# A one-core transformer block with routed experts: VectorE's late table work split over three pairs of tiles, and one weight copy moved into a wait

## The edit

- The w1 copy of tile 2 moves from behind rows_in(2) to the middle of the probabilities' normalization of the last group, ahead of o_norm, which waits for a factor from GpSimd.
- late_places moves from behind add_bias(5) and the w1 copy of tile 9 to behind add_bias(6) and the copy of tile 10. The first half of late_tables (rowtab) follows it there, where the whole of late_tables stood.
- The second half of late_tables (held, exptab, and the increment of tables to 3) becomes late_experts. It is issued after add_bias(8), ahead of the w1 copy of tile 12, the first that reads exptab for a late tile. VectorE's own wait for tables moves there too.
- late_counts keeps its place. TensorE's, SyncE's and GpSimd's programs are unchanged.

```diff
@@ late_tables
                     nc.vector.tensor_copy(rowtab[:, late], rowf[:, n])
+
+                def late_experts():
+                    n, late = slice(0, NLATE), slice(NEARLY, NTILE)
 
                     nc.vector.memset(same[:, 0:1], 0.0)
@@
-                norm_probs(NT - 1, lambda: o_norm(NT - 3))
+
+                def between():
+                    w1_in(2, 2)
+                    o_norm(NT - 3)
+
+                norm_probs(NT - 1, between)
                 rows_in(1, 0, 1)
                 logits(LASTP - 1)
                 o_out(NT - 2)
                 route(LASTP - 1)
                 residual(NT - 1)
                 rows_in(2, 0, 2)
-                w1_in(2, 2)
                 o_norm(NT - 2)
@@
                 for t in range(YB, NEARLY, 2):
-                    if t + 2 == NEARLY:
-                        dve.wait_ge(tables, 3)
                     rows_in(t + 2, (t + 2) // U, (t + 2) % U)
                     rows_in(t + 3, (t + 3) // U, (t + 3) % U, b=6)
                     for v in (t, t + 1):
                         add_bias(v, v // U, v % U)
+                        if v == 8:
+                            late_experts()
+                            dve.wait_ge(tables, 3)
                         w1_in(v + 4, v)
+
                         if v == 4:
                             late_counts()
-                        if v == 5:
+                        if v == 6:
                             late_places()
-                        if v == 6:
                             late_tables()
```

## The computation

```python
h = patches @ tok_W + tok_b                      # class token in front
h = h + attention(layernorm(h))                  # 12 heads, causal
x = layernorm(h)
probs = softmax(x @ gate_w + gate_b)             # 8 experts
topk_probs, topk_idx = top_k(probs, 2); topk_probs /= sum(topk_probs)
hid = gelu(einsum('nc,ech->neh', x, w1) + b1)
expert_out = einsum('neh,ehc->nec', hid, w2) + b2
h = h + sum(topk_probs * expert_out[topk_idx])
```

## Baseline

| | |
|---|---|
| median of 3 | 529.83 us (528.53 to 530.45) |
| the profiled execution, time and span | 531.6 us, 529.9 us |
| granted TensorE clock | 0.996 (mean) |
| busy: TensorE, VectorE, ScalarE, GpSimd | 97%, 62%, 44%, 35% |
| TensorE on the chain that ended last | 94% |
| VectorE, late_counts (first to last operation) | 350.44 to 352.18 us |
| VectorE, late_places | 355.28 to 356.90 us |
| VectorE, late_tables up to the copy to rowtab | 360.42 to 362.71 us |
| VectorE, the rest of late_tables | 362.65 to 363.82 us |
| VectorE, one w1 copy | 0.77 us median, x44 |

### Its profile

The page is one execution under the profiler, slowest core; times in us unless marked ns, Lnnn a source line. Parts: engine busy times, 40 slices in busy tenths (PEclk is TensorE's granted clock), DMA queues, the critical chain, the costliest instruction groups (busy, mean ns, idle before and its releaser), DMA issues.

```text
span 529.9 us, 13692 instructions
## 1 busy us (share of the span) xinstructions
PE 513.4 (97%) x4607; PEld 487.5 (92%) x4608; DVE 327.4 (62%) x1077; ACT 235.6 (44%) x670; POOL 185.1 (35%) x217
## 2 busy tenths in 40 slices
PE   8999999999999999999999999998999999999992
PEld 7999999999999999999999987898999999999992
DVE  2796775766767676778867677677454545353520
ACT  0362253454445445444554445443545454444441
POOL 6332200115142351415234252754335333333333
PEclk9999999999999999999999999999999999999998
DMA  8865077201010110101010741363323423233212
GB/s 318 237 208 163 2 261 99 73 8 35 8 34 13 30 28 21 34 8 34 10 33 23 275 166 27 77 120 51 46 47 46 60 37 49 40 47 42 37 16 30
DMA packets 32876, 38.39 MB, mean 72 GB/s; under 512 B 8922, under 2 KB 28664, under 8 KB 32312
## 3 DMA queue, kind: packets, MB, share of 16 engines
q1 hardware_dynamic: 20282, 24.33, 16.1%
q0 software_dynamic: 11968, 8.09, 11.5%
q10 hardware_dynamic: 576, 5.31, 2.6%
HBM read 26.61 MB, written 11.03 MB: 71 GB/s over the span
## 4 chain that ended last, share of the span: by engine, by line
PE 94%; DVE 1%; issue 1%; DMA 1%; DVEq 0%; POOL 0%; ACT 0%; ACTq 0%; POOLq 0%
PE bank L1467 16%; PE bank L1265 14%; PE bank L1428 12%; PE bank L1240 9%; PE bank L1366 8%; PE bank L1285 8%; PE bank L1423 7%; PE bank L1307 5%; PE bank L1353 5%; PE bank L1340 5%; PE bank L1300 2%; DMA wb<-in_tok_wt 1%; PE bank L1408 1%; PE bank L1409 1%; PE bank L1249 1%
## 5 line engine op out<-in xcount | busy, mean ns | idle before, releaser
L531 POOL DMA_INDIRECT out<-yout,idx x44 | 69.8, 1587 | 110.8 <-DMA out<-yout,idx 46.4
L665 ACT ACTIVATE hidt<-bank,w1f 128x128 f32<-128x128 f32 x264 | 73.0, 375 | 56.2 <-PE bank L1428 52.0
L1467 PE MATMUL bank<-w2s,hidt 128*128 x528 | 93.1, 326 | 0.0
L1467 PEld LDWEIGHTS bank<-w2s,hidt 128*128 128x128 f32 x528 | 84.8, 190 | 0.2 <-issue 0.2
L473 POOL DMA_INDIRECT queue<-xr,sli x44 | 64.0, 1455 | 55.9 <-issue 55.9
L1265 PE MATMUL bank<-xpar,wpq 128*128 128x222 f32 (+3 forms) x660 | 82.9, 279 | 0.2 <-issue 0.2
L1265 PEld LDWEIGHTS bank<-xpar,wpq 128*128 128x128 f32 (+1 forms) x660 | 76.7, 191 | 1.4 <-issue 0.4
L1428 PE MATMUL bank<-x,w1f 128*128 128x128 f32 x528 | 68.6, 280 | 0.0
L1428 PEld LDWEIGHTS bank<-x,w1f 128*128 128x128 f32 x528 | 63.3, 191 | 3.0
L618 ACT COPY qk<-bank 128x444 f32<-128x444 f32 (+1 forms) x66 | 34.2, 518 | 59.2 <-PE bank L1265 59.2
L1058 DVE TENSOR_TENSOR ysum<-bank,b2s 128x192 f32<-128x192 f32 x43 | 15.3, 357 | 65.4 <-PE bank L1467 64.9
(11 more groups left out here) (209 smaller groups left out, 727.3 us busy)
## 6 DMA issues: line engine op xcount, KB each, us to landing
wb<-in_xt SPq DMA_DIRECT2D x10, 666.0 KB, 4.9
xq<-queue SPq DMA_DIRECT2D x44, 97.0 KB, 2.0
w1x<-in_w SPq DMA_DIRECT2D x1, 3072.0 KB, 11.8
w2s<-in_w ACTq DMA_DIRECT2D x1, 2880.0 KB, 10.8
out<-h SPq DMA_DIRECT2D x21, 83.2 KB
w2s<-in_w ACTq DMA_DIRECT2D x1, 1728.0 KB, 8.1
w1x<-in_w SPq DMA_DIRECT2D x6, 256.0 KB, 10.9
wb<-in_w_qkv SPq DMA_DIRECT2D x1, 1152.0 KB, 10.2
```

Source lines behind the costliest of these rows:

```text
L531: nc.gpsimd.indirect_dma_start(out=acc[:, :], out_offset=bass.IndirectOffsetOnAxis(idx[u][:, :], 0), in_=yout[u][:, :], in_offset=None, bo ...
L665: last = nc.scalar.activation(hidt[v][:, c, :], bank[1 + 2 * v + c % 2][:, c // 2 * P:(c // 2 + 1) * P], ACT.Gelu, bias=w1f[u % 4][:, F + ...
L1467: last = mm(bank[y_bank(t, u)][:, 0:D], hidt[u % 2][:, k, :], w2_f[:, bass.ds(e * (KH * D) + k * D, D)], start=(k == 0), stop=(k == KH - 1))
```

## On the chip

New time over old: 0.9968, so close to no change.

The changed kernel took 527.94 us (527.64 to 528.90, 7 executions) beside 529.91 us (528.53 to 531.46, 7 executions) for the kernel before on the same chip. The ratio is 0.9968, with an interval from 0.9953 to 0.9983: 0.3% faster, clear of noise, within half a per cent.

The account below looks back on a forecast made before the run. TensorE was taken to bound the kernel, busy 97% of the span, so only its idle near the moved work counted: 0.76 + 1.56 - 0.55 = 1.8 us less, giving 528.1 us, range 526.7 to 529.9 us.

Parts of the forecast that it names:

- 0.76 us for a w1 copy moved into a wait: Ahead of tile 2's up product: the copy costs nothing in VectorE's 2.10 us wait, so TensorE's 0.76 us idle goes.
- 0.55 us given back at tiles 10 and 11: Ahead of tiles 10 and 11: TensorE's wait grows from 0.40 to about 0.95 us.
- second term: Ahead of tiles 8 and 9: without late_places' 1.65 us ahead of rows_in(8), TensorE's 1.56 us wait goes.
- nothing from the second half of the tables: Behind add_bias(8): the rest of the tables, 1.2 us, falls where TensorE has over 4 us of products queued.
- strongest risk: Tiles 12 and 13: late rows load too late, TensorE stalls 1.5 to 3 us, time about 531 us.
- 4.7 us later: On VectorE: the tables semaphore reaches 3 some 4.7 us later, and SyncE loads the late rows behind it.

Follow-up runs that it names:

- second pair of traces: The kernel before and the changed kernel run again with no edit on another chip: 529.67 us and 527.45 us (ratio 0.9956).

## Afterwards

### Why the prediction was right, and which of its terms were not

The prediction was 528.1 us from a sum of 1.8 us saved, and 527.94 was measured. The sum was 0.76 us for a w1 copy moved into a wait, plus 1.56 us for late_places no longer ahead of the rows of tiles 8 and 9, less 0.55 us given back at tiles 10 and 11. By the traces its second term is the main cause; the others were off and partly cancelled, and two effects that it did not name add to it. The timed medians do not confirm that ranking.

**Main cause: TensorE's wait ahead of tiles 8 and 9 is gone, but for 0.1 to 0.2 us.** Before, VectorE ran four operations of the late tables (355.28 to 356.90 us) and only then copied the rows that TensorE needed next, and TensorE stood 1.56 us (1.60 us in a second trace). With the places behind that copy the stage from the first down product to the up product of tile 8 fell from 31.58 to 30.14 us, and from 31.67 to 30.03 us in a second pair of traces: 1.44 and 1.64 us, the largest lasting difference of any stage. The work is not smaller, it lies where VectorE waits for TensorE anyway. With the tables spread and the copy left alone that wait was gone too (the up product started 2.13 us after the down product before it, where 2.04 us is usual); with the copy moved and the tables left alone it stood at 1.72 us. So the cause of that wait is shown. What it is worth in time is not: with the tables spread alone the kernel took 528.84 us, 1.1 us less than before and not clear of none (0.9976 to 1.0001), and with the copy moved alone 527.82 us, as short as the 527.94 us of both changes together. From tile 0's up product to the end the traces do show a difference: 215.83 us with the copy alone, 214.78 and 215.04 us with both.

**The moved copy saved 0.3 to 0.5 us of its 0.76.** The prediction said that the copy costs nothing in VectorE's 2.10 us wait for a factor from GpSimd. It does cost: the factor is made by two small operations of GpSimd, and the copy now runs beside the first. That operation took 0.24 and 0.25 us in the four traces with the copy elsewhere and 0.62 to 0.85 us in the five with it there or just ahead, and in all five it ended 0.07 to 0.09 us after the copy did. The factor comes later, the next rows come later, and TensorE waits 0.41 us ahead of tile 1's up product. The chain in the changed kernel, GpSimd's side:

```profile
314.02 1.36 POOL L473 DMA_INDIRECT queue<-xr,sli  x1 [0.31 <-issue]
315.42 0.62 POOL L457 TENSOR_SCALAR veb<-mvb 111x1 f32<-111x1 f32 x1
316.12 0.57 POOL L459 TENSOR_TENSOR rsb<-veb,mhalf 111x1 f32<-111x1 f32 x1
```

The copy on VectorE ran from 315.07 to 315.96 us. The Trainium skill (SBUF — State Buffer, Who interferes with whom) says that VectorE and GpSimd share one pair of ports as an exclusive lock, and that copies which use both ports contend for it: whoever is first holds it for its whole instruction. The traces agree: in none of the five did the operation end before the copy, and the copy takes 0.77 us alone and up to 1.38 us beside a scatter's issue.

**The gain had a part that no wait shows: TensorE's clock.** Ahead of the 0.76 us idle TensorE had run small products (37 rows) and a handful of 8-column ones. In two of three traces that keep this idle, the granted clock then fell from 1.00 to 0.50, from 2.4 to 1.2 GHz, for some 3 us, and the stage from tile 2's up product to the first down product took 3.87 and 4.06 us instead of 2.52: 1.4 to 1.5 us. It differs from execution to execution. A mean clock of 0.992 or less, taken here as its sign, was seen in 15 of 59 executions of the kernel before and in 6 of 12 with only the tables spread, but in 3 of 40 of the four kernels without the idle. And when five products of no use filled the idle and nothing else changed, it was 0 of 11, and the kernel took 529.34 us beside 529.89 us, a ratio of 0.9987 (0.9978 to 0.9997). At 15 in 59 the clock is worth about 0.35 us of the mean (an estimate, 0.25 times 1.4). So it is part of why moving the copy alone measured 2.1 us below the kernel before, but not all: 0.4 us of waiting, 0.35 us of clock and the 0.7 us of the late loop (below) make some 1.5 us, and the rest is open. The sign is a rough one: one trace with the half clock had a mean clock of 0.993, and with only the tables spread the six executions with a low mean clock were no longer than the other six (528.79 and 528.86 us). In the kernel before, the 15 had a median of 530.5 us and the other 44 one of 529.65 us. The Trainium skill (TensorE: Matmul & The Clock Gate, Part 1: The HAM clock gate) says that the gate follows how busy the engine has been and that it can hit the same kernel differently from run to run. The counts agree: 15 of 59 executions of one kernel, and 0 of 11 with the idle filled.

**What is given back was put in the wrong place.** The prediction expected 0.55 us at the rows of tiles 10 and 11, from a wait of 0.40 us that would grow, and nothing from the second half of the tables, since TensorE has over 4 us of products queued behind add_bias(8). Three things were off.

- The 0.40 us was chance. In the first trace one operation of the tables (L1014) took 0.57 us beside a scatter of GpSimd; in the second it took 0.24 us, and there was no wait.
- It did not grow to 0.95 us as a rule: ahead of tiles 10 and 11 TensorE waited some 0.2 and 0.27 us in the two traces of the changed kernel and 0.41 us with the tables spread alone. Only with the spread tables and the copy issued still earlier did it reach 0.99 us, in a trace of a long execution.
- The queued products hide VectorE's work, but not what hangs on it: SyncE loads the late rows only once exptab is there. Tile 13's rows were sent for at 368.56 us and landed 1.9 us later, at 370.5, just as TensorE came to transpose them, and down(10) followed with a hole of 0.5 us in the weight loads. In three traces tile 10's down product started 0.9 to 1.1 us after that landing (370.46 to 371.38, 369.42 to 370.31, 371.29 to 372.35). From tile 10's to tile 12's up product the changed kernel takes 9.26 and 9.21 us instead of 8.75. With exptab written together with the rows' table, that stage took 8.76 us, but the wait ahead of tiles 10 and 11 was then 1.53 us.

So 0.25 us (first pair of traces) to 0.80 us (second pair) is given back, about what the prediction took off, by another way; in the long execution just named it was 2.1 us. It had named the late loads as its strongest risk, with 1.5 to 3 us if the delay behind exptab was the entry of SyncE's loop. It was not: the first load now comes 1.0 us after exptab instead of 2.5 us, and so it did in a second trace of the kernel before. SyncE also waits for the last scattered rows. In the five traces where exptab is not written later than before, the load came 1.0 to 2.5 us after exptab, but 4.55 to 4.61 us after the end of the last scatter in all of them; so before the change the scatter seems to set it. That is read from the traces, and no run tests it. Nor did the table come 4.7 us later, as the prediction had it: exptab was written 2.05 us later, 3.5 us later counted from tile 0's up product.

**Not explained: 0.7 to 0.8 us in the late loop.** From tile 12's up product to the end both traces of the kernel before and the filled kernel take 153.0 to 153.4 us, and all six traces with a changed order on VectorE 152.3 to 152.6 us. 0.35 to 0.44 us of it is a wait on VectorE's rows in the first turn of the loop. Most of the rest is spread below what the view lists: later in the loop three of the pairs of tiles took 8.95 to 8.96 us in the three traces and 8.84 to 8.85 us in the six. The filled kernel changes only TensorE's program and keeps the loss, so the loss seems to go with VectorE's order; what in it is open.

Summed for the first pair of traces: 0.53 (copy) + 1.44 (tiles 8 and 9) - 0.25 (given back) + 0.74 (late loop) = 2.45 us, with 0.01 lost between tile 2's up product and the first down product. The three terms that the prediction spoke of make 1.72 us there, and 1.15 us in the second pair. The medians fell by 1.97 and by 2.44 us. So the time was hit in part by luck: the clock and the loop stood in for what the copy and the late loads lost.

### What to carry to other kernels

Side work of a helper engine belongs behind the copy that feeds the main engine, not ahead of it: count what stands between the helper's last wait and that copy. A gap on one engine is not free for the others: see what runs beside it on GpSimd before a large VectorE copy goes in, and see which other engine starts on a semaphore that moves with the work. Time each of two changes alone as well as both: here the traces and the medians rank the two differently. And where a short idle follows small products on TensorE, compare the mean clock over many executions; it can cost more than the idle itself, and only in some of them.

### What the runs showed of the hardware that was not expected

- A pause of 0.76 us behind small products was followed, in two of three traces, by some 3 us at 0.50 of the clock. A low mean clock, its sign, was seen in 15 of 59 executions with the pause and in none of 11 with it filled.
- A w1 copy of 128x1158 takes 0.77 us on VectorE, 0.89 to 1.38 us where it meets a scatter's issue on GpSimd, and a 111x1 operation of GpSimd takes 0.62 to 0.85 instead of 0.24 us beside that copy.
- A row load that lands when TensorE is about to use it costs more than the lateness: the product behind the transposes started 0.9 to 1.1 us after the landing, though the transposes themselves lost at most 0.3 us.
- Two executions of the same program reached the same product at 309.98 and 312.67 us, so one profile of each kernel showed twice the difference that the medians show.
